# Eight-core four-layer kernel: order of work around the turn in the recurrence stage, and of the statistics in the low-rank stage

### What is the reference?

```python
# layer 1: gated complex recurrence, then a 4096-wide MLP       (stages A, B)
# layer 2: int8-scaled gated MLP, 3072 wide                     (stage C)
# layer 3: time mix with a linear recurrence                    (stage D)
xn = layernorm(x); prev = shift_by_one(xn)
xk, xv, xr = (xn * m + prev * (1 - m) for m in (tmk, tmv, tmr))
k, v, r = xk @ Wk.T, xv @ Wv.T, sigmoid(xr @ Wr.T)
S[t] = sigmoid(decay_w) * S[t - 1] + k[t] * v[t]
out = x + r * (S @ Wo.T)
# layer 4: low-rank MLP                                         (stage E)
h = gelu(((x @ U1) @ V1) + b1)
out = ((h @ U2) @ V2) + b2
# between the layers a residual with a layernorm of the layer's output,
# and a layernorm ahead of the next layer's matmuls
```

### Which lines change?

In a recurrence tile TensorE computes r's first block before the turn, and ScalarE's sigmoid of that block comes ahead of its copies of the turn. ScalarE's end of block 1 (fin_block) moves into the next tile, those of blocks 2 and 3 move by one step, and the scaling for r is spread over five steps. In the stage's first tile std, nmz and z_d of the last block of the stage before move to the second tile, and the mixes for k and v start one step sooner. In the low-rank stage the turn is done in two halves, after v1 numbers 23 and 26; the last v2 block comes after 28 and not 27; VectorE does post_e and the next y_e between the statistics and normalisations of the next tile; GpSimd's rs and rq alternate. The bank order in Places follows.

```diff
--- before.py
+++ after.py
@@ -26,7 +26,7 @@
 
 
 GA, GB, GC, GD, GE, GEND = 0, 9, 18, 27, 36, 44
-E_TURN, E_LAG, E_V2 = 24, 4, (6, 12, 18, 27)
+E_TURN, E_LAG, E_V2 = (23, 26), 4, (6, 12, 18, 28)
 
 COLS = (("b1", 32), ("ln1g", 8), ("ln1b", 8), ("ln2g", 8), ("ln2b", 8), ("lnw", 8), ("lnb", 8), ("tmk", 8),
         ("tmv", 8), ("tmr", 8), ("dw", 8), ("fb1", 32), ("flag", 1), ("ld", 1), ("fr", 1))
@@ -75,8 +75,8 @@
             self.full.append(sum(key[0] == "down" for key in self.m))
             last[pair] = self.m[key]
 
-        def turn(g):
-            for c in range(4):
+        def turn(g, part=0, of=1):
+            for c in range(4 // of * part, 4 // of * (part + 1)):
                 bank(("t", g, c), "act" if g < GB or GD <= g < GE else "dve")
 
         turn(0)
@@ -118,10 +118,11 @@
                 bank(("k", g, i), "act")
                 bank(("v", g, i), "dve")
             if g > GD:
-                turn(g + 1)
                 for b in range(4):
                     bank(("r", g, b, 0), "act")
                     bank(("r", g, b, 1), "act")
+                    if b == 0:
+                        turn(g + 1)
                     duo(("down", g, b), b % 2)
         for g in range(GE, GEND):
             if g == GE:
@@ -129,8 +130,8 @@
                     bank(("p", g, r), "dve")
             for j in range(32):
                 bank(("v1", g, j), "act")
-                if j == E_TURN and g + 1 < GEND:
-                    turn(g + 1)
+                if j in E_TURN and g + 1 < GEND:
+                    turn(g + 1, E_TURN.index(j), 2)
             if g + 1 < GEND:
                 for r in range(2):
                     bank(("p", g + 1, r), "dve")
@@ -593,10 +594,10 @@
     def __init__(self, k, e):
         self.k, self.e = k, e
 
-    def turn(self, g):
-
-        k, e = self.k, self.e
-        for c in range(4):
+    def turn(self, g, part=0, of=1):
+
+        k, e = self.k, self.e
+        for c in range(4 // of * part, 4 // of * (part + 1)):
             key = ("t", g, c)
             k.free(e, key)
             ps = k.bank(key)[:, :].bitcast(BF16)
@@ -758,7 +759,6 @@
                 ins.then_inc(k.pg, 1)
             if g == GD:
                 continue
-            self.turn(g + 1)
             if g == GD + 1:
                 e.wait_ge(k.s_wr, 16)
                 e.wait_ge(k.s_wo, 16)
@@ -774,6 +774,7 @@
                         if c == 7:
                             ins.then_inc(k.pg, 1)
                 if b == 0:
+                    self.turn(g + 1)
                     e.wait_ge(k.ss, 8 * (g - GD))
                 key = ("down", g, b)
                 k.duo_free(e, key)
@@ -837,8 +838,8 @@
                     e.wait_ge(k.s_u2, 16)
                 if j >= E_LAG:
                     self.u2(g, j - E_LAG)
-                if j == E_TURN and g + 1 < GEND:
-                    self.turn(g + 1)
+                if j in E_TURN and g + 1 < GEND:
+                    self.turn(g + 1, E_TURN.index(j), 2)
                 if g > GE and j in E_V2:
                     if g == GE + 1 and j == E_V2[0]:
                         e.wait_ge(k.s_v2, 16)
@@ -1261,17 +1262,15 @@
             if i == 0:
                 self.post_c(g - 1, 3)
             if i == 1:
-                self.std(g - 1, 3)
-            if i == 2:
-                self.nmz(g - 1, 3)
                 self.difference(g + 1)
+            if i == 3:
+                self.mix(g + 1, "k", 0)
             if i == 4:
-                self.mix(g + 1, "k", 0)
+                self.mix(g + 1, "k", 1)
             if i == 5:
-                self.mix(g + 1, "k", 1)
+                self.mix(g + 1, "v", 0)
             if i == 6:
-                self.mix(g + 1, "v", 0)
-        self.mix(g + 1, "v", 1)
+                self.mix(g + 1, "v", 1)
         own.wait()
         own.mark(e.tensor_mul(k.scol[:, :], k.scol[:, :], k.flag[:, 0:1].broadcast_to([128, 8])))
         for g in range(GD + 1, GE):
@@ -1280,6 +1279,11 @@
                 self.ro(g - 1, 3)
             for i in range(8):
                 self.state(g, i)
+                if g == GD + 1:
+                    if i == 0:
+                        self.std(GD - 1, 3)
+                    if i == 1:
+                        self.nmz(GD - 1, 3)
                 if g > GD + 1:
                     if i == 0:
                         self.post_d(g - 1, 2)
@@ -1362,17 +1366,19 @@
                 self.st(n, 0)
                 self.st(n, 1)
                 self.zn(n, 0)
-                self.st(n, 2)
-                self.zn(n, 1)
-                self.st(n, 3)
             if g > GE:
                 self.y_e(g - 1, 0)
             if more:
+                self.st(n, 2)
+                self.zn(n, 1)
+            if g > GE:
+                self.post_e(g - 1, 0)
+                self.y_e(g - 1, 1)
+            if more:
+                self.st(n, 3)
                 self.zn(n, 2)
                 self.zn(n, 3)
             if g > GE:
-                self.post_e(g - 1, 0)
-                self.y_e(g - 1, 1)
                 self.post_e(g - 1, 1)
                 self.y_e(g - 1, 2)
                 self.post_e(g - 1, 2)
@@ -1586,28 +1592,31 @@
             self.k_out(g, i)
             if i == 0:
                 self.fin_block(g - 1, 3)
-            if i in (3, 4):
-                self.scale(g + 1, "k", 4 * i - 12, 4 * i - 8)
-            if i in (5, 6):
-                self.scale(g + 1, "v", 4 * i - 20, 4 * i - 16)
-        self.z_d(g - 1, 3)
+            if i in (2, 3):
+                self.scale(g + 1, "k", 4 * i - 8, 4 * i - 4)
+            if i in (4, 5):
+                self.scale(g + 1, "v", 4 * i - 16, 4 * i - 12)
         for g in range(GD + 1, GE):
             more = g + 1 < GE
             for i in range(8):
                 self.k_out(g, i)
                 if i:
                     self.cast(g, i - 1)
-                if i < 4:
-                    self.scale(g, "r", 2 * i, 2 * i + 2)
+                if i < 5:
+                    self.scale(g, "r", (0, 1, 3, 4, 6)[i], (1, 3, 4, 6, 8)[i])
+                if g == GD + 1 and i == 4:
+                    self.z_d(GD - 1, 3)
                 if g > GD + 1:
-                    if i == 1:
+                    if i == 0:
+                        self.fin_block(g - 1, 1)
+                    if i == 2:
                         self.fin_block(g - 1, 2)
-                    if i == 4:
+                    if i == 5:
                         self.fin_block(g - 1, 3)
             self.cast(g, 7)
+            self.sig(g, 0)
             if more:
                 self.ev_turn(g + 1)
-            self.sig(g, 0)
             if more:
                 self.scale(g + 1, "k", 0, 8)
                 self.scale(g + 1, "v", 0, 4)
@@ -1616,7 +1625,6 @@
                 self.scale(g + 1, "v", 4, 8)
             self.fin_block(g, 0)
             self.sig(g, 2)
-            self.fin_block(g, 1)
             self.sig(g, 3)
 
     def run_e(self):
@@ -1631,8 +1639,8 @@
                 e.activation(k.eh[:, j % 8, :], k.bank(key)[:, :], AF.Gelu_apprx_tanh, bias=k.fb1[:, j:j + 1],
                              scale=1.0).then_inc(k.ra, 1)
                 if j == 3 and g == GE:
-                    self.fin_block(g - 1, 2)
-                    self.fin_block(g - 1, 3)
+                    for b in (1, 2, 3):
+                        self.fin_block(g - 1, b)
                 if j == 3 and g > GE + 1:
                     self.fin_block(g - 2, 3)
                 if g > GE and j in (14, 20, 26):
@@ -1835,12 +1843,11 @@
         for g in range(GE, GEND):
             if g == GE:
                 self.rq(g - 1, 3)
-            if g + 1 < GEND:
-                for b in range(4):
+            for b in range(5):
+                if b < 4 and g + 1 < GEND:
                     self.rs(g + 1, b)
-            if g > GE:
-                for b in range(4):
-                    self.rq(g - 1, b)
+                if b > 0 and g > GE:
+                    self.rq(g - 1, b - 1)
         for b in range(4):
             self.rq(GEND - 1, b)
 
```

### What does the profiler show before the change?

One profiled execution on the slowest core, in us unless ns is written; L12 is line 12 of the kernel. 1 busy time (PEld: TensorE's weight loads), 2 busy tenths in 40 slices (PEclk: granted clock), 3 DMA queues, 4 the chain that ended last, 5 costly groups with the idle time before them and its releaser, 6 DMA issues.

```text
span 3329.4 us, 44913 instructions; the slowest of 8 cores (3321.0 to 3329.4 us)
## 1 busy us (share of the span) xinstructions
PE 3193.9 (96%) x15600; PEld 1475.9 (44%) x15600; DVE 1564.7 (47%) x2735; ACT 1109.4 (33%) x1606; POOL 432.4 (13%) x451
## 2 busy tenths in 40 slices
PE   5999999999999999999999999999989999999997
PEld 2444444444444444444444444444444444444443
DVE  7773322322232222333343333333267777776776
ACT  3554122212221231121121121121345655636655
POOL 3554111111110111000000000000000000001111
PEclk8999999999999999999999999999999999999998
DMA  6778412321231167521121121121722122263443
GB/s 167 195 191 170 129 64 70 102 63 64 77 101 58 64 142 155 118 73 61 37 82 61 36 83 61 35 84 57 133 89 76 64 95 87 85 158 133 157 154 127
DMA packets 89793, 329.29 MB, mean 99 GB/s; under 512 B 9955, under 2 KB 10339, under 8 KB 86502
## 3 DMA queue, kind: packets, MB, share of 16 engines
q1 hardware_dynamic: 55878, 193.63, 18.4%
q0 software_dynamic: 8640, 51.91, 9.8%
q10 hardware_dynamic: 25056, 80.89, 6.1%
HBM read 278.68 MB, written 99.61 MB: 114 GB/s over the span
## 4 chain that ended last, share of the span: by engine, by line
PE 85%; DVE 7%; issue 3%; ACT 2%; DMA 1%; POOL 1%; DVEq 0%; ACTq 0%; POOLq 0%; SPq 0%
PE p L721 22%; PE p L705 15%; PE p L692 15%; PE p L733 11%; PE p L772 4%; PE p L783 3%; PE p L757 3%; PE p L750 3%; PE p L662 2%; PE p L807 2%; PE p L834 2%; PE p L609 2%; DVE ssq L1225 1%; PE p L819 1%; DVE p L873 1%
## 5 line engine op out<-in xcount | busy, mean ns | idle before, releaser
L721 PE MATMUL p<-xnT,cw 128*128 128x512 bf16 x3456 | 748.8, 379 | 3.8 <-DVE hc L1127 3.8
L721 PEld LDWEIGHTS p<-xnT,cw 128*128 128x128 bf16 x3456 | 338.4, 98 | 412.8 <-issue 6.0
L692 PE MATMUL p<-xnT,w_sb 128*128 128x512 bf16 x2304 | 498.7, 379 | 0.0
L705 PE MATMUL p<-w_sb,h 128*128 128x512 bf16 x2304 | 498.7, 379 | 0.0
L1451 ACT ACTIVATE res<-res,qnm 128x1024 f32<-128x1024 f32 x136 | 155.8, 1146 | 742.9 <-DVE res L952 742.9
L733 PE MATMUL p<-wd_sb,hc 128*128 128x512 bf16 x1728 | 374.4, 379 | 0.0
L1127 DVE SCALAR_TENSOR_TENSOR hc<-p,sg 128x512 bf16<-128x512 f32 x216 | 149.2, 691 | 468.8 <-PE p L721 468.4
L692 PEld LDWEIGHTS p<-xnT,w_sb 128*128 128x128 bf16 x2304 | 225.4, 98 | 271.8
L705 PEld LDWEIGHTS p<-w_sb,h 128*128 128x128 bf16 x2304 | 225.1, 98 | 269.7
L1534 ACT ACTIVATE sg<-p 128x512 f32<-128x512 f32 x216 | 129.0, 597 | 602.4 <-PE p L721 593.1
L1520 ACT ACTIVATE h<-p,cols_sb 128x512 bf16<-128x512 f32 x288 | 197.7, 687 | 336.4 <-PE p L692 332.4
(11 more groups left out here) (183 smaller groups left out, 3125.7 us busy)
## 6 DMA issues: line engine op xcount, KB each, us to landing
s_t<-res ACTq DMA_DIRECT2D x104, 512.0 KB, 2.6
res<-s_t SPq DMA_DIRECT2D x100, 512.0 KB, 3.9
xin<-s_t SPq DMA_DIRECT2D x54, 512.0 KB, 5.7
res<-xs SPq DMA_DIRECT2D x40, 512.0 KB, 4.4
x1r<-x_t SPq DMA_DIRECT2D x36, 512.0 KB, 6.0
w_sb<-w POOLq DMA_DIRECT2D x32, 512.0 KB, 12.1
xin<-x_t SPq DMA_DIRECT2D x32, 512.0 KB, 5.7
out<-res ACTq DMA_DIRECT2D x32, 512.0 KB, 2.7
```

Source lines behind the costliest of these rows:

```text
L692: ins = e.matmul(k.bank(key)[:, :], k.w1[:, i, c, :], x[:, c, :], start=(c == 0), stop=(c == 7))
L705: ins = e.matmul(ps[:, TT * h:TT * h + TT], hh, k.w2[:, c, TT * h:TT * h + TT], start=(c == 0), stop=(c == 31))
L721: ins = e.matmul(k.bank(key)[:, :], k.cw[:, s, c, :], x[:, c, :], start=(c == 0), stop=(c == 7))
```

### How fast was the old version?

| | before |
|---|---|
| timed runs (2), median | 3858.21 us (3775.5 to 3940.91) |
| the profiled execution, its own time | 3331.13 us |
| span of its slowest core | 3329.4 us (8 cores: 3321.0 to 3329.4) |
| mean granted TensorE clock of the cores | 0.985 to 0.988 |
| TensorE busy | 3193.9 us, 96% |
| VectorE busy | 1564.7 us, 47% |
| ScalarE busy | 1109.4 us, 33% |
| chain that ended last | TensorE 85%, VectorE 7%, issue 3%, ScalarE 2% |

### What was expected?

TensorE, busy 96% of the span, was taken to bound the kernel. Terms 27.8 + 12 + 5 + 8 - 5 gave about 48 us of 3331 us, 1.4%; 3858 x 0.986 made about 3803 us, range 3715 to 3885.

### Faster or slower?

Run time went down by 0.77%.

The change made the kernel 0.8% faster: ratio 0.9923 to before, 95% interval 0.9909 to 0.9936. The kernel's runs fall into an undisturbed level (before 3327 to 3332 us, after 3301 to 3305 us) and longer ones in which the cores of a die ran at a lower clock; the ratio compares the undisturbed ones, and the 3858.21 us given ahead of the forecast was the median of two disturbed runs.

A forecast was written before the change was run, and what follows sets the result against it.

The forecast's parts named there:

- The wait for ScalarE's copies, 27.8 us: Steady recurrence tiles: the turn's four banks wait for ScalarE's copies before r's first block; 27.8 us in seven waits would go.
- TensorE's slow clock behind that wait: Recurrence tiles: r's first block took 5.08 us against 3.62 later; 8 x 1.46, about 12 us, would be won.
- The 5.0 us wait for mixd in the first tile: Recurrence stage's first tile: moving the last block's statistics out should remove this single wait, 5.0 us.
- Given back: 5 us of new waits over the stage: Recurrence stage: copies start some 3.6 us later, tile 5.5 us shorter; mixd's 9.6 us slack shrinks to about nothing, costing 5 us.
- 8 us from the low-rank stage: Low-rank stage: earlier residual shrinks the 9.1 us waits for ye, split turn eases a similar bank wait; 8 us won.
- The danger named: Recurrence tiles: VectorE makes tiles wait for mixd, clock falling; 8 x 8 us lost against 48 won, about 3880 us; slower 0.05.
- Within 2%: Whole kernel: measured time within 2% of before, chance 0.70, against 0.25 for faster by over 2% and 0.05 for slower.

### Why was the prediction right in kind, too large in size, and carried to the wrong base?

The main cause of the outcome is one edit: r's first block goes ahead of the transposes of the next tile ("the turn"). Made alone on the old kernel it gave a ratio of 0.9936; with it alone undone the changed kernel kept only 0.9977, against 0.9923 for the whole. It gives less than it frees, because each recurrence tile turned from a wait at the turn into a closed loop through ScalarE and VectorE of 60.0 us, where TensorE's work is 57.0 (estimated from the spacing of the matmuls' starts: 16 k or v groups of 1.727, 8 r or down blocks of 3.453, a turn of 1.79 us). The forecast was 48 us of 3331, a ratio of 0.986; the two traces differ by 26.6 us.

- **The wait for ScalarE's copies, 27.8 us, would vanish: right.** It is gone in the changed kernel, and all 27.8 us came back when the order was undone.
- **TensorE's slow clock behind that wait would vanish with it: right, and worth more than forecast.** The forecast took 1.46 us a tile, 12 us in all, from one tile, which was one of the short ones. Before, r's first block took 4.9 to 6.3 us behind its wait, 15.9 us more in all than eight blocks of 3.62 us; after, it takes 3.61 us, and the granted clock over the steady tiles rose from 0.96 to 1.00. Over the first 4 us of such a block the granted clock was 0.50: the weight loads started 0.43 us apart, that is 1.2 GHz, and later matmuls run 0.216 us apart (3.453 / 16), 2.4 GHz. The Trainium skill, TensorE: Matmul & The Clock Gate, section "Wait — 56ns, not 53.3ns?", states 426.7 and 215.7 ns for matmuls of 512 columns at the two levels; the trace agrees.
- **The 5.0 us wait for mixd in the first tile would go: mostly.** It fell to 1.8 us, and the v group behind it from 3.6 to 1.9 us. With a smaller wait for kv the edits of the first tile brought 5.7 us on top of the order.
- **Given back: 5 us of new waits over the stage. This is the first step that failed.** In the recurrence stage TensorE's waits for kv (VectorE's product of k and v) rose from 5.5 to 19.6 us, and 4.1 us of waits for the sigmoid inside the turn were new: 18.2 us. The forecast saw the copies start later against a shorter tile, but priced that by one reader, the first v group, which needs mixd. That reader kept 3.0 us of slack (mixd done at 2653.55, read at 2656.55). VectorE was late everywhere else: without a gap over 0.2 us from 2640.88 on, it freed the bank of the next r block only at 2684.62. A steady tile lost 6.2 us before (63.2 - 57.0) and 3.2 us after (60.2 - 57.0): of about 6 us freed, half was given back, some 19 us over six tiles. A further new loss was not seen at all. At the seam to the low-rank stage VectorE has four more blocks to normalise; there one v group waited 7.1 us for kv and ran at the slow clock behind it, which ate what the change had freed in the last tile: for the same work that stretch is 0.5 us longer than before. That the steady loss was the loop and not the crowding of residuals between the scans was shown by giving VectorE more to do: with half of the turn's copies moved to it, in time it spent waiting for them, the tile fell to 57.3 us and the whole to a ratio of 0.9892 (0.9861 to 0.9923).
- **8 us from the low-rank stage: the second step that failed; it was about 2 us, and they were lost again.** The stage took 339.0 us before, 339.1 us after, and 341.1 us with the low-rank edits alone undone (ratio 0.9921, 0.9892 to 0.995, too wide to settle this by itself). Those edits cut the waits for ye by 6.4 us, but 10.0 us of waits for gelu stood up in front of the split turn. What they won went to another part of the change: three deferred ends of blocks now stand in ScalarE's queue between the first gelus. The wait behind them is 2.3 us before and with the order alone changed, where the first low-rank tile took 37.7 us both times. It is 3.7 us in every kernel with the deferred ends, and that tile took 39.0 us with all but the order, 39.8 us without the low-rank edits and 40.1 us with the whole change.
- **The danger named, tiles made to wait by VectorE with the clock falling behind each wait, came half true.** VectorE did set the tile, but not by mixd, and in the steady tiles its waits came in pieces of at most 1.1 us, at which the granted clock stayed 1.00. In the recurrence stage only the wait of 7.1 us was followed by slow matmuls (a v group of 3.57 us); in the low-rank stage the one of 3.7 us was too.
- **The time was forecast as 3803 us, from 3715 to 3885, and is 3301 to 3305 us: the third step that failed, and the largest in microseconds.** The forecast multiplied its ratio by the median of two timed runs, 3858 us, and not by the profiled 3331 us, from which every term had been read. The shortest runs of the kernel before took 3327 to 3332 us. That base, and not the ratio, puts the measured time some 500 us under the forecast. The ratio was forecast as 0.986 and is 0.9923. "Within 2%" was the likeliest case and came true; the ratio was helped by a miss the other way, as the slow blocks were worth 4 us more than forecast and hid some of what the new waits cost.

Left open: no run put the deferred end of block 1 back by itself, so its share of the 1.3 to 2.4 us in the first low-rank tile is not shown.

### What carries over to other kernels?

When a wait is taken out of a repeated tile, don't price the return by the one reader that looks nearest: follow the ring of buffers once round, from the moved operation through every engine back to itself, and compare its length with the busy time of the engine that should bind. The ring can close without the engine that stands waiting: here, as the trace reads, it ran through VectorE and ScalarE. An edit that delays the head of that ring adds its delay to each tile, and idle time on another engine right at that place is where work can be moved for nothing. Here a wait that let the clock fall cost more than itself (3.9 us, and 1.3 to 2.6 us in the block behind it), while pieces of at most 1.1 us did not. And a forecast in microseconds starts from the execution whose trace it was read from: if the timed runs lie far from it, that has to be settled first.

### What did the runs show of the hardware?

After idle stretches of about 4 us the slow phase had two lengths by turns: first blocks of 6.26, 5.10 and 6.20 us in three tiles with the same 3.94 us wait, so that tiles alternated between 63.8 and 62.6 us. VectorE's affine copy of a turned 128x512 bf16 half bank took 0.55 us where ScalarE's took 0.78 us, both out of PSUM and side by side.
